# Ten more tiles transposed by DMA, and three weights loaded in 24 pieces

## What was changed

The constant `TD = 6` takes the place of `TPB = 16` wherever it is decided which tiles TensorE transposes: tiles 6 to 15 now go through the transposing DMA too. The loads of the three weights are cut into 8 pieces each; GpSimd issues one piece after the transposing DMA of each of the tiles 6 to 29 has landed. The later second load of `s_wo` is in 8 pieces as well, issued together.

```diff
+TD = 6
-    LOADS_WO = 16
+    LOADS_WO = 16 * 8
     def xt_ready(eng, t):
-        if t < TPB:
+        if t < TD:
             eng.wait_ge(a_xt, t + 1)
         else:
-            eng.wait_ge(d_xt[t % 2], 16 * ((t - TPB) // 2 + 1))
+            eng.wait_ge(d_xt[t % 2], 16 * ((t - TD) // 2 + 1))
...
         for t in range(NF, NT):
             Y.wait_ge(v_xn, t + 1)
-            if t >= TPB:
+            if t >= TD:
                 Y.dma_start_transpose(out=xnt3(t), in_=s_xn[t % 2]).then_inc(d_xt[t % 2], 16)
             load_x(t + 3)
...
+        def load_chunk(s_w, w_d, d_w, c, cols):
+            G.dma_start(out=s_w[:, cols * c:cols * (c + 1)],
+                        in_=w_d[128 * c:128 * (c + 1), :]).then_inc(d_w, 16)
...
         G.wait_ge(t_kv, NF)
-        load_w(s_wo, wo_d, d_wo, 8)
-        load_w(s_wq, wq_d, d_wq, 8)
-        load_w(s_win, win_d, d_win, 8)
         G.memset(s_kb[0], 0.0)
         G.memset(s_bd[0], 0.0).then_inc(g_zero, 1)
+        for t in range(TD, TD + 24):
+            G.wait_ge(d_xt[t % 2], 16 * ((t - TD) // 2 + 1))
+            c = (t - TD) % 8
+            if t < TD + 8:
+                load_chunk(s_wo, wo_d, d_wo, c, 1024)
+            elif t < TD + 16:
+                load_chunk(s_wq, wq_d, d_wq, c, 1024)
+            else:
+                load_chunk(s_win, win_d, d_win, c, 2048)
...
         G.wait_ge(t_oa, 4 * NG)
-        load_w(s_wo, wo_d, d_wo, 8)
+        for c in range(8):
+            load_chunk(s_wo, wo_d, d_wo, c, 1024)
...
# ScalarE
-            if t + 1 < TPB:
+            if t + 1 < TD:
                 copy_xt(t + 1, 4)
...
# VectorE, before it writes s_xn
-            if NF + 2 <= t < TPB + 2:
+            if NF + 2 <= t < TD + 2:
                 V.wait_ge(t_xt, t - 1)
-            elif t >= TPB + 2:
-                V.wait_ge(d_xt[k], 16 * ((t - TPB) // 2))
+            elif t >= TD + 2:
+                V.wait_ge(d_xt[k], 16 * ((t - TD) // 2))
...
# TensorE
-            if t + 1 < TPB:
+            if t + 1 < TD:
                 T.wait_ge(a_v, NF)
                 if t > NF:
                     T.wait_ge(a_xt, t + 1)
                 transpose_xn(t + 1, 4)
...
-                T.wait_ge(d_wq, 16)
+                T.wait_ge(d_wq, 16 * 8)
...
-                T.wait_ge(d_win, 16)
+                T.wait_ge(d_win, 16 * 8)
```

More of the change, by code:

```diff
@@ L327, in prog_pool @@
         G.wait_ge(v_bd, 1)
-        G.wait_ge(d_xt[0], 16 * TPB // 2)
+        G.wait_ge(d_xt[0], 16 * (NT - TD) // 2)
         G.memset(s_kb[1], 0.0)
@@ L461, in prog_act @@
                 if g == 0 and p == 0:
-                    S.wait_ge(d_xt[1], 16 * TPB // 2)
+                    S.wait_ge(d_xt[1], 16 * (NT - TD) // 2)
                 if g == 0 and p == 1:
```

## What the kernel has to compute

```python
xn = _layernorm(x)
x  = x + attn(xn, Wq, bq, Wk, bk, Wv, bv, Wo, bo) + ffn(xn, W_in, b_in, W_out)

# attn: 16 heads of 64, feature map f(u) = where(u > 0, u + 1, exp(u))
q, k, v = f(split(xn @ Wq.T + bq)), f(split(xn @ Wk.T + bk)), split(xn @ Wv.T + bv)
kv  = einsum('bhnd,bhnm->bhdm', k, v)
out = einsum('bhnd,bhdm->bhnm', q, kv) / maximum(einsum('bhnd,bhd->bhn', q, k.sum(2)), 1e-6)
attn = merge(out) @ Wo.T + bo

# ffn: 8 binary trees of 255 nodes; only the 8 nodes on a row's path in each tree count
logits = xn @ W_in.T + b_in
masked = silu(logits) * path_mask(logits > 0)
ffn = masked @ W_out.T
```

## Where the time went without the edit

| | before |
|---|---|
| median of 3 runs | 958.67 us (957.85 to 958.77) |
| the profiled execution's own time | 958.19 us |
| its span, slowest core | 957.1 us (cores 955.2 to 957.1) |
| TensorE busy | 940.2 us, 98% of the span |
| weight loads of TensorE / VectorE / ScalarE busy | 45% / 43% / 34% |
| TensorE's share of the chain that ended last | 96% |
| granted TensorE clock of the cores | 0.996 to 1.0 of full speed |
| DMA busy share, 80 to 100 us / 140 to 160 us | 1.05 / 0.48 |

### One profiled run, no edit

How to read it: one execution, slowest core, us unless ns; L and a number is a source line. 1 busy time by engine, 2 the same in 40 slices (tenths; PEclk the granted TensorE clock), 3 DMA queues, 4 the chain that set the end, 5 groups by cost and what they waited for, 6 DMA issues and landing times.

```text
span 957.1 us, 13208 instructions; the slowest of 8 cores (955.2 to 957.1 us)
## 1 busy us (share of the span) xinstructions
PE 940.2 (98%) x4908; PEld 433.2 (45%) x4908; DVE 416.3 (43%) x617; ACT 327.8 (34%) x450; POOL 17.9 (2%) x29
## 2 busy tenths in 40 slices
PE   6999999999999999999999999999999999999998
PEld 4444444444444444444444444444444444444443
DVE  4555556655567117314711641471156117314611
ACT  2344444444364007304510630373045007304500
POOL 3010000000010000000000000000000000000000
PEclk9999999999999999999999999999999999999999
DMA  9969945545374130022012102800320130022011
GB/s 174 205 130 202 200 110 99 100 104 105 91 109 68 49 108 20 1 91 86 1 45 96 36 1 88 155 21 1 110 67 1 45 110 22 1 93 84 1 45 66
DMA packets 40334, 75.15 MB, mean 79 GB/s; under 512 B 19280, under 2 KB 19408, under 8 KB 40272
## 3 DMA queue, kind: packets, MB, share of 16 engines
q1 hardware_dynamic: 31600, 55.40, 19.9%
q0 software_dynamic: 8528, 18.88, 13.0%
q10 hardware_dynamic: 144, 0.03, 0.0%
HBM read 72.20 MB, written 16.78 MB: 93 GB/s over the span
## 4 chain that ended last, share of the span: by engine, by line
PE 96%; DMA 1%; DVE 1%; ACT 1%; issue 1%; POOL 0%; DVEq 0%; ACTq 0%; POOLq 0%
PE p L919 23%; PE p L706 23%; PE p L887 22%; PE p L859 12%; PE p L908 12%; PE p L878 1%; PE p L724 1%; DMA s_kvw<-wkt 1%; PE p L738 1%; PE p L698 1%; DMA s_wq<-x 1%; PE p L897 0%; ACT s_xnt L352 0%; ACT s_wo L366 0%; DVE s_msk L612 0%
## 5 line engine op out<-in xcount | busy, mean ns | idle before, releaser
L706 PE MATMUL p<-s_kvw,s_xnt 128*128 128x512 bf16 x1024 | 230.4, 381 | 4.7 <-DMA s_kvw<-wkt 2.7
L887 PE MATMUL p<-s_xnt,s_win 128*128 128x512 bf16 x1024 | 225.9, 379 | 1.4 <-DVE s_msk L612 1.4
L919 PE MATMUL p<-s_kvw,s_msk 128*128 128x512 bf16 x1024 | 226.4, 379 | 0.0
L641 DVE TENSOR_TENSOR s_x<-p,s_x 128x1024 f32<-128x1024 f32 x31 | 38.0, 1225 | 281.7 <-PE p L919 281.7
L887 PEld LDWEIGHTS p<-s_xnt,s_win 128*128 128x128 bf16 x1024 | 100.1, 98 | 122.5 <-issue 2.2
L919 PEld LDWEIGHTS p<-s_kvw,s_msk 128*128 128x128 bf16 x1024 | 100.2, 98 | 120.8
L418 ACT ACTIVATE s_phi<-p,s_bcol 128x512 bf16<-128x512 f32 x64 | 43.7, 683 | 321.2 <-PE p L859 321.2
L706 PEld LDWEIGHTS p<-s_kvw,s_xnt 128*128 128x128 bf16 x1024 | 98.6, 98 | 121.1 <-issue 8.5
L908 PE MATMUL p<-s_wo,s_phi 128*128 128x512 bf16 x512 | 115.9, 379 | 0.0
L859 PE MATMUL p<-s_xnt,s_wq 128*128 128x512 bf16 x512 | 114.6, 379 | 0.0
L908 PEld LDWEIGHTS p<-s_wo,s_phi 128*128 128x128 bf16 x512 | 50.1, 98 | 60.4
(11 more groups left out here) (85 smaller groups left out, 440.5 us busy)
## 6 DMA issues: line engine op xcount, KB each, us to landing
s_x<-x SPq DMA_DIRECT2D x60, 512.0 KB, 4.4
y<-s_x SPq DMA_DIRECT2D x31, 512.0 KB, 2.6
s_wo<-wot POOLq DMA_DIRECT2D x2, 2048.0 KB, 22.0
s_win<-wint POOLq DMA_DIRECT2D x1, 4096.0 KB, 67.7
s_kvw<-woutt POOLq DMA_DIRECT2D x1, 4096.0 KB, 31.0
s_wq<-x SPq DMA_DIRECT2D x4, 512.0 KB, 7.5
s_kvw<-wkt POOLq DMA_DIRECT2D x8, 256.0 KB, 10.6
s_kvw<-wvt POOLq DMA_DIRECT2D x8, 256.0 KB, 23.4
```

The source lines that it names most:

```text
L641: V.tensor_tensor(s_x[buf_x(s)], pp[slot], s_x[buf_x(s)], ALU.add).then_inc(v_y, 1)
L706: i = T.matmul(pp[slot][:, 512 * half:512 * (half + 1)], s_xnt[g][:, 512 * c + 128 * q:512 * c + 128 * (q + 1)], s_w[:, 1024 * c + 512 * h ...
L887: i = T.matmul(pp[slot][:, 512 * ab:512 * (ab + 1)], s_win[:, 2048 * c + c0:2048 * c + c0 + 128], s_xnt[g][:, 512 * c:512 * (c + 1)], star ...
L919: i = T.matmul(pp[slot][:, 512 * half:512 * (half + 1)], s_msk[:, 512 * n + 128 * i_:512 * n + 128 * (i_ + 1)], s_wout[:, 1024 * n + 512 * ...
```

## Measured

The kernel needs nearly the same time, 0.21% less.

| | before | after |
|---|---|---|
| median of 20 runs of each | 958.84 us | 956.77 us |
| ratio, 95% interval | | 0.9979 (0.9971 to 0.9988) |
| the profiled execution's own time | 958.19 us | 954.04 us |
| its span, slowest core (all cores) | 957.1 us (955.2 to 957.1) | 953.0 us (949.8 to 953.0) |
| wait of TensorE for a transposing DMA, all 8 cores together | 0 | 1.1 us, on two cores |

The change is faster by 0.21%, 2.1 us, about half of what was forecast. The profiled execution is the fastest of the twenty, and that is part of the story: executions of the changed kernel lie between 954.0 and 960.9 us.

The account below looks back on a forecast made before the run. TensorE was taken to bound the first stage: ten tiles giving back 0.45 us each make 4.5 us, so 958.67 - 4.5 = 954.2 us, put at 954.4 us with small stalls at the change-over; range 953.2 to 957.5 us.

Parts of the forecast that it names:

- The gain of a tile: First stage: each tile no longer transposed by TensorE takes 7.38 us instead of 7.83, 0.45 us less; ten tiles give 4.5 us.
- The deadline: First stage: K projection needs the transposed tile 6.3 us after DMA issue; the DMA takes 3.6 us, leaving 2.7 us spare.
- The step that failed: First stage: third-weight pieces may still be moving when the next transpose starts, lengthening it 1 to 2 us, within the slack.
- the prediction's sum: Whole kernel: 958.67 - 4.5 = 954.2 us, with a few small stalls at the change-over making 954.4 us likeliest.
- The rival's mechanism: First stage: transposes beside pieces stretch 2.2 times to 7.9 us, missing by 1.6 us; 973 or 961 us; slower given 0.10.

## Afterwards

### Why the prediction was half right

**The gain of a tile was right.** A tile without TensorE's transposes was put at 7.38 us in place of 7.83, ten of them at 4.5 us. Undisturbed cores gained 212.88 - 208.41 = 4.47 us, and with the third weight's loads taken out the kernel took 954.59 us against 958.94 before, ratio 0.9956 (0.9944 to 0.9968). The forecast was 954.4.

**The deadline was about right.** A transposing DMA was given 6.3 us from its issue until TensorE needs the tile. Where nothing was late it had 6.2 us at tiles 8 to 19 and 6.2 to 7.1 us at tiles 23 to 30. On a core where one released the projection 7.6 us after its issue, TensorE waited 0.83 us, so there it had 6.8 us.

**The step that failed is how much a piece of the third weight lengthens a transpose.** The prediction said that such a piece may still be moving when the next transpose starts and may "lengthen it by 1 to 2 us, within the slack", from a median of 3.6. The overlap was right, the size was not. In the kernel before, the transposes of tiles 23 to 30 took 3.1 us in the median of all cores; beside the pieces they took 5.2 us in one profiled execution of the change and 6.0 us in another, 2.1 and 2.9 us more. The latest took 7.4 and 9.2 us, past the deadline: 2 of 64 in the first execution and 8 of 64 in the second made TensorE wait, 0.3 to 2.3 us each time.

The main cause of the missing 2 us is this: the 512 KB pieces of the third weight run beside the transposing DMAs of tiles 23 to 30, and some of these miss their deadline. With those loads replaced by copies on the chip, and nothing else changed, the ratio to the kernel before went from 0.9982 to 0.9956 on the same chip, and in the profiled execution no core waited; the pieces of the other two weights, 256 KB each, cost nothing measurable (0.9952 without them).

The measured 956.77 us lies within the stated range of 953.2 to 957.5 us, near its slow end, but by luck: the prediction's sum held no wait beside the third weight.

**Why waits on some cores cost more than their mean.** The time is that of the slowest of eight cores. In the change the mean core gained 956.39 - 953.08 = 3.3 us, the slowest core only 957.97 - 956.32 = 1.65 us. With no third weight the two gains are 4.3 and 4.2 us, so the loads cost the mean core 1.0 us and the slowest 2.5 us. The prediction reckoned with a typical transpose; with eight of them beside large pieces on each of eight cores, the latest ones set the time.

**Part of the loss was bought in tiles that the change seemed to leave alone.** Tiles 23 to 30 were transposed by DMA before too, but beside tile loads only (DMA busy share 0.40 around 225 us); the weights had long landed. Cutting the loads into pieces moved them there (0.95). With the pieces alone, and TensorE still transposing tiles 6 to 15, the kernel was slower than before, 1.0011 (1.0002 to 1.0021), four of eight profiled cores waited for a transpose, and the transposes of tiles 23 to 30 took 5.5 us in the median. That is about two fifths of the 2.5 us (the slowest core averaged 959.2 us against 958.2); whether the rest comes from tiles running 0.45 us closer together earlier on, or from chance among few executions, was not separated.

**The rival's mechanism was the right one, at a smaller size.** The strongest rival in the prediction had the transposes stretch 2.2 times beside a piece, to 7.9 us: 973 us if beside all 24 pieces, 961 us if beside the eight largest alone. Only the eight largest stretched them, 1.7 and 1.9 times in the median, and most still met a deadline of up to 7.1 us, so the loss was 2.5 us and not 6.5. Whole loads instead of pieces, with the ten tiles still on the transposing DMA, took 990.77 us: there TensorE waited 31 us for transposes. So at this place in the program the loads had to be cut up for the ten tiles to move, and the last eight pieces are what halves the gain.

**What is open.** Spreading the bytes evenly, 320 to 352 KB behind each transpose, did not bring the gain back (0.9974, 0.9958 to 0.9991), and tiles before 160 us waited on two cores. That run also cut the loads into more and shorter rows, so a safe size, or a safe place for the third weight, was not found. The pieces of the third weight differ from the others in size and in place, behind the last tiles; no run changed one without the other, so that it is the 512 KB is argued and not shown.

### What to carry to other kernels

A transfer that the critical engine needs by a deadline is to be judged by its slowest case beside the traffic that the change puts next to it, not by its median in a quiet stretch: here 3.1 us in a quiet stretch, but 5.2 to 6.0 in the median and 9.2 at worst beside the large pieces, against 6.2 to 7.1 us until it is needed. A median over all transfers of a kind can hide the few that the change put under load. When a load is cut into pieces paced by another transfer, look at where the last pieces now run and what was quiet there before, and note that a late pacer pushes the piece in front of its own successor. With the slowest core as the metric, read all cores of the trace: one profiled execution may be the lucky one.

### What the runs showed of the hardware

- A transposing DMA lands later beside loads on another queue: after 5.2 and 6.0 us beside 512 KB pieces (medians of two profiled executions, in place of 3.1), the latest after 9.2 us. Beside whole weight loads its issue alone took 11.9 and 14.3 us on one core in place of 1.2, and one landed after 39.8 us. Plain tile loads were late there too (21.7 us in the median of the three issued between 60 and 112 us, 4.2 us over the whole program), so no run shows that a transpose suffers more than a plain load. The Trainium skill, "DMA: Bandwidth & Descriptors", section "Queues, rings and completion order", says that each DMA engine takes turns between its queues packet by packet. That fits a transpose waiting among the packets of a load, as in the 8.9 us beside a 512 KB piece; no run here shows the single turns.
- A wait for data may cost more than its length. On one core of the changed kernel and one of a kernel with 320 to 352 KB of weights behind every transpose, after TensorE had stood for 2.08 and 2.29 us, the next 16 matmuls took 5.28 and 5.30 us in place of 3.6; the granted clock over the 5.5 us behind the first wait averaged 0.69 (0.68 over 5.4 us in the other case), so the engine ran at 1.2 GHz for part of them and at 2.4 GHz for the rest. On another core of the changed kernel the 16 matmuls after a wait of 2.26 us took 3.61 us, so the drop does not follow each such wait.
